# Four row buffers in the routing stage, shared tiles ahead of list tiles, and list results added into the output by DMA

**Trace summary.** The page is one execution under the profiler, slowest core; times in us unless marked ns, Lnnn a source line. Parts: engine busy times, 40 slices in busy tenths (PEclk is TensorE's granted clock), DMA queues, the critical chain, the costliest instruction groups (busy, mean ns, idle before and its releaser), DMA issues.

```text
span 1137.2 us, 27160 instructions
## 1 busy us (share of the span) xinstructions
PE 928.9 (82%) x5661; PEld 814.5 (72%) x5662; DVE 630.6 (55%) x2159; ACT 578.4 (51%) x1571; POOL 591.7 (52%) x981
## 2 busy tenths in 40 slices
PE   2575675575672269999999999999889999899996
PEld 2475565564562247888888888888768888788885
DVE  3586776776674323444444444444334444688886
ACT  3474464464461134555555555555445556455553
POOL 2227557657656724555545545445435554566654
PEclk9786766766765579999999999999999999999998
DMA  7855655644648375333343433334644331777775
GB/s 252 289 187 188 218 181 183 225 179 177 230 178 288 128 265 200 111 110 108 112 152 120 167 108 108 112 108 156 226 160 144 108 102 38 208 209 203 208 207 149
DMA packets 80562, 193.40 MB, mean 170 GB/s; under 512 B 14094, under 2 KB 51598, under 8 KB 76432
## 3 DMA queue, kind: packets, MB, share of 16 engines
q1 hardware_dynamic: 57872, 129.95, 36.8%
q0 software_dynamic: 21504, 61.90, 14.5%
q10 hardware_dynamic: 1152, 1.18, 0.3%
HBM read 103.43 MB, written 91.64 MB: 172 GB/s over the span
## 4 chain that ended last, share of the span: by engine, by line
PE 62%; DMA 11%; POOL 8%; DVE 8%; issue 6%; ACT 2%; SPq 2%; ACTq 0%; POOLq 0%; DVEq 0%
PE bank L1172 16%; PE bank L1173 15%; PE bank L1174 15%; POOL lists L497 8%; PE bank L1154 5%; PE bank L1190 5%; DMA lists<-ring,pos 5%; DMA ring<-split_w 2%; DMA xs<-lists 2%; PE bank L1128 2%; PE bank L1120 1%; DVE ring L729 1%; PE bank L1110 1%; ACT ring L636 1%; DMA ring<-routed 1%
## 5 line engine op out<-in xcount | busy, mean ns | idle before, releaser
L522 POOL DMA_INDIRECT routed<-ysb,dest x208 | 204.4, 983 | 267.6 <-issue 222.3
L497 POOL DMA_INDIRECT lists<-ring,pos x192 | 192.6, 1003 | 132.1 <-DVE pos L932 76.4
L669 ACT ACTIVATE hTh<-bank 128x256 fp32r<-128x256 f32 x272 | 104.5, 384 | 257.8 <-PE bank L1190 257.8
L1005 DVE TENSOR_TENSOR hTl<-bank,hTh 128x256 fp32r<-128x256 f32 x272 | 115.1, 423 | 209.5 <-ACT hTh L669 209.0
L1172 PE MATMUL bank<-ring,xTh 128*128 x416 | 184.5, 444 | 1.6 <-issue 1.5
L999 DVE TENSOR_TENSOR xTl<-bank,xTh 128x256 fp32r<-128x256 f32 x272 | 114.8, 422 | 113.6 <-ACT xTh L664 111.7
L1173 PE MATMUL bank<-ring,xTl 128*128 x416 | 166.4, 400 | 0.0
L1174 PE MATMUL bank<-ring,xTh 128*128 x416 | 165.1, 397 | 0.0
L664 ACT ACTIVATE xTh<-bank 128x256 fp32r<-128x256 f32 x272 | 104.5, 384 | 96.2 <-PE bank L1154 96.2
L1172 PE MATMUL bank<-ring,hTh 128*128 x416 | 134.5, 323 | 0.0
L533 POOL TENSOR_TENSOR ring<-ring 128x256 f32<-128x256 f32 x128 | 99.2, 776 | 64.1 <-DMA ring<-routed 59.1
(11 more groups left out here) (146 smaller groups left out, 1977.4 us busy)
## 6 DMA issues: line engine op xcount, KB each, us to landing
xs<-lists SPq DMA_DIRECT2D x208, 144.0 KB
split_w<-ring SPq DMA_DIRECT2D x16, 1536.0 KB, 6.1
ring<-split_w SPq DMA_DIRECT2D x16, 1536.0 KB
ring<-routed SPq DMA_DIRECT2D x64, 384.0 KB, 3.9
ring<-in_weights SPq DMA_DIRECT2D x17, 768.0 KB, 8.1
X<-in_x POOLq DMA_DIRECT2D x16, 512.0 KB, 4.8
out<-X SPq DMA_DIRECT2D x64, 128.0 KB, 3.7
routed<-ysb,dest POOLq DMA_INDIRECT x208
```

The lines of the kernel that those rows point to most:

```text
L497: nc.gpsimd.indirect_dma_start(out=lists, out_offset=bass.IndirectOffsetOnAxis(ap=pos[p][:, i:i + 1], axis=0), in_=x2[p][:, j, :], in_offs ...
L522: nc.gpsimd.indirect_dma_start(out=routed, out_offset=bass.IndirectOffsetOnAxis(ap=dest[u][:, 0:1], axis=0), in_=ysb[u % 4][:], in_offset= ...
L669: nc.scalar.activation(hTh[:, u % 2].rearrange("p k t -> p (k t)"), p_hT[u % 2][:, 0:FF], ACT.Copy).then_inc(s_hh, 1)
L1005: nc.vector.tensor_tensor(hTl[:, u % 2].rearrange("p k t -> p (k t)"), p_hT[u % 2][:, 0:FF], hTh[:, u % 2].rearrange("p k t -> p (k t)").b ...
```

**Starting point.**

- time, median of 3 runs: 1140.22 us (1137.39 to 1140.91)
- span of the profiled execution: 1137.2 us
- TensorE / VectorE / ScalarE / GpSimd busy: 928.9 / 630.6 / 578.4 / 591.7 us
- TensorE busy, 100 to 300 us: 130.59 of 200 us, granted clock 0.66 and 0.70
- TensorE busy, 560 to 700 us: 140.00 of 140 us, granted clock 1.00
- VectorE busy, 100 to 300 us: 142.60 of 200 us
- memory traffic: 103.43 MB read, 91.64 MB written

**Task.**

```python
def reference(x, adj, W, a, gate_w, expert_bias, shared_gate_up, shared_down, expert_gate_up, expert_down):
    # x: 64 x 128 x 256 float32, adj: 128 x 128; 16 experts, top 3, d_ff 256
    X = layernorm(x)
    h = X @ W                                            # 256 -> 128
    e = leaky_relu(h @ a[0] + swapaxes(h @ a[1], 1, 2), 0.2)
    alpha = softmax(e + -1e9 * (1 - adj))
    x = x + concatenate([alpha @ h, h], axis=-1)
    xf = layernorm(x).reshape(-1, 256)                   # 8192 tokens
    shared_out = swiglu(xf @ shared_gate_up.T) @ shared_down.T
    affinity = sigmoid(xf @ gate_w.T)
    _, sel = top_k(affinity + expert_bias, 3)
    sel_aff = take_along_axis(affinity, sel, axis=1)
    gating = sel_aff / (sel_aff.sum(-1, keepdims=True) + 1e-9)
    expert_out = every expert's swiglu MLP of xf
    routed_out = einsum('tk,tkd->td', gating, the selected rows of expert_out)
    return x + (shared_out + routed_out).reshape(x.shape)
```

**Modification.** The routing marks the three best by replacing them in the scores and comparing, and sorts the places instead of building one-hot rows; the mask is added in a TensorE product; a row carries its token number, written by GpSimd. The normalized rows have four buffers, the list tiles eight. SyncE loads x. The 64 shared tiles run first and store their rows to the output; list tiles follow, and each result is added into the output rows by an accumulating indirect DMA. Because tokens repeat across experts, the first scatter of an expert waits until those of the earlier experts have landed (a fifth row of the table holds that start). The output gets one more tile, which takes the padded rows and is cut off. The loops of the first half are unrolled. The core of the diff:

```diff
-        x2 = [in_slot(3, i * GS * ROW, GS, ROW) for i in range(2)]
+        x2 = [in_slot(2 + i // 2, (i % 2) * GS * ROW, GS, ROW) for i in range(XB)]      # XB = 4
-        xs = [sb(f"xs_{i}", [P, ROW], F32) for i in range(4)]
+        xs = [sb(f"xs_{i}", [P, ROW], F32) for i in range(8)]
-        ysb = [sb(f"ysb_{i}", [P, D], F32) for i in range(4)]
-        yr = ring[:, 0].rearrange("p h c -> p (h c)").bitcast(F32).rearrange("p (u c) -> p u c", u=4)
+        ysb = [X1[:, i] for i in range(8)]
...
         def each_tile(body):
+            return "shared" if 0 <= j + lag < TILES else "list" if TILES <= j + lag < TOTAL else None
...
 @block.sync
+            load_x(0, 0)
+            load_expert(0)
+            load_expert(1)
+            for i in range(XB):
+                sp.wait_ge(s_scat[i], 16 * GROUP_SCATTERS * (GROUPS // XB))
+            load_expert(2)
...
+                if kind(j, in_a, -3) == "shared":
+                    sp.wait_ge(s_fin, j - 2)
+                    sp.dma_start(out[bass.ds(j - 3, 1)].squeeze(0), X1[:, bass.ds(j - 3, 1)].squeeze(1))...
...
 @block.gpsimd
+            def token_numbers(a, p):
+                wait(pool, s_scat[a % XB], 16 * GROUP_SCATTERS * (a // XB))
+                nc.gpsimd.tensor_copy(x2[a % XB][:, :, TAG].bitcast(I32),
+                                      cs[:, C_TOK + GS * a:C_TOK + GS * a + GS].bitcast(I32)).then_inc(s_tok, 1)
-            stages(pool, (2, add_h), (0, scatter))
+            stages((2, add_h), (0, token_numbers), (0, scatter))
-            def add_routed(t, u, r0):
...
+            def scatter_y(j, u, r):
+                start = pool.value_load(table[0:1, 4, bass.ds(j - TILES, 1)], min_val=0, max_val=SLOTS)
+                landed = [in_register(pool, (start + (3 - i)) // 4 * 16 + 16) for i in range(4)]
+                one = in_register(pool, 16 * (r - TILES // 4) + 16)
+                ready = in_register(pool, j - TILES + 1)
+                pool.wait_ge(s_const, 16 * CONSTS)
+                for i in range(4):
+                    pool.wait_ge(s_ys[i], one if i == u % 4 else landed[i])
+                pool.wait_ge(s_y, ready)
+                pool.wait_ge(s_dest, ready)
                 nc.gpsimd.indirect_dma_start(
-                    out=routed, out_offset=bass.IndirectOffsetOnAxis(ap=dest[u][:, 0:1], axis=0),
-                    in_=ysb[u % 4][:], in_offset=None, bounds_check=TOKENS * TOP - 1,
-                    oob_is_err=False).then_inc(s_ys[u % 4], 16)
+                    out=out_rows, out_offset=bass.IndirectOffsetOnAxis(ap=dest[u][:, 0:1], axis=0),
+                    in_=ysb[u], in_offset=None, compute_op=ALU.add).then_inc(s_ys[u % 4], 16)
...
 @block.scalar
             def norm2(b, p):
                 act.wait_ge(s_x1[8], b + 1)
-                wait(act, s_scat[p], 16 * GROUP_SCATTERS * r)
+                wait(act, s_scat[b % XB], 16 * GROUP_SCATTERS * (b // XB))
...
 @block.vector
-                    last = nc.vector.max_index(topi[:, j], top8[:, j], score[:, j])
+                    last = nc.vector.match_replace(rest[:, j], top8[:, j], score[:, j], -HUGE)
+                    nc.vector.tensor_tensor(taken[:], rest[:, :, 0:E], score[:, :, 0:E], ALU.not_equal)...
+                nc.vector.tensor_tensor(place1[:], p_rk.rearrange("p (j e) -> p j e", j=GS), taken[:], ALU.mult)...
+                    last = nc.vector.max(pos8[:, j], place1[:, j])
+                nc.vector.tensor_scalar(pos[a % XB][:], pos8[:, :, 0:TOP], -1.0, None, ALU.add).then_inc(s_pos, 1)
...
+            def take_dest(j, u, r, e):
+                dve.wait_ge(s_xl[u], 16 * ((r - TILES // 4) // 2) + 16)
+                nc.vector.tensor_copy(dest[u][:], xs[u][:, TAG:TAG + 1].bitcast(I32))
+                nc.vector.tensor_copy(gate_j[u][:], xs[u][:, bass.ds(e + GATE, 1)]).then_inc(s_dest, 1)
...
-                nc.vector.tensor_tensor(xt, yr[:, u % 4, 0:D], xt, ALU.add).then_inc(s_fin, 1)
...
 @block.tensor
+                nc.tensor.matmul(p_n[:].rearrange("p (j n) -> p j n", j=GS), ident_b[:],
+                                 mask_b[:].unsqueeze(1).to_broadcast([P, GS, P]), start=True, stop=False)
```

More of the change, by code:

```diff
@@ L125, in build @@
         shared = sb("shared", [P, 2, WX], F32R)
-        table = sb("table", [1, 4, 2 * P], I32)
+        table = sb("table", [1, 5, 2 * P], I32)
         counts_i = sb("counts_i", [1, E], I32)
@@ L160, in build @@
-        sel = sb("sel", [P, GS, E], F32)
-        den = sb("den", [P, 3, GS], F32)
+        den = sb("den", [P, 2, GS], F32)
         before = sb("before", [P, 2, E], BF16)
         newly = sb("newly", [P, E], F32)
-        rankb = sb("rankb", [P, GS, E], F32)
-        posf = sb("posf", [P, GS, TOP], F32)
-        pos = [sb(f"pos_{i}", [P, GS * TOP], I32) for i in range(2)]
+        pos = [sb(f"pos_{i}", [P, GS, TOP], I32) for i in range(XB)]
         def in_slot(slot, at0, *shape):
             size = math.prod(shape)
-            assert at0 + size <= 2 * WX
-            flat = ring[:, EARLY + slot].rearrange("p h c -> p (h c)").bitcast(F32)[:, at0:at0 + size]
+            assert slot >= 2 and at0 + size <= 2 * WX
+            flat = ring[:, slot].rearrange("p h c -> p (h c)").bitcast(F32)[:, at0:at0 + size]
@@ L184, in build @@
[L184 to L188 removed]
+        x2 = [in_slot(2 + i // 2, (i % 2) * GS * ROW, GS, ROW) for i in range(XB)]
+        xn1 = in_slot(4, 0, 2 * GS, D).rearrange("p (i j) d -> p i j d", i=2)
@@ new lines, in build @@
+        xnT = in_slot(4, 2 * GS * D, KD, GS * P)
+        att = in_slot(5, 0, GS, P)
+        prob = in_slot(5, GS * P, GS, P)
+        probT = in_slot(5, 2 * GS * P, GS, P)
+        x2T = in_slot(5, 3 * GS * P, KD, GS * P)
+        wts = in_slot(5, (3 + KD) * GS * P, D)
+        wst = in_slot(6, 0, WX)
+        adj_i = in_slot(7, 0, P).bitcast(I32)
+        ez, aff1, aff, place1 = (in_slot(7, P + i * GS * E, GS, E) for i in range(4))
+        score, rest = (in_slot(7, 3 * P + i * GS * (E + BIG), GS, E + BIG) for i in range(2))
@@ L191, in build @@
+        top8, pos8 = (in_slot(7, 5 * P + i * GS * 8, GS, 8) for i in range(2))
+        sel = in_slot(7, 6 * P, GS, E + 1)
+        hsb = in_slot(6, WX, 2 * GS, O + 2).rearrange("p (i j) d -> p i j d", i=2)
         cnt = sb("cnt", [P, E], F32)
@@ L226, in build @@
         s_const = sem("const_loaded")
-        s_x = [sem(f"x_loaded{i}") for i in range(2)]
+        s_x = [sem(f"x_loaded{i}") for i in range(GROUPS)]
         s_wa = sem("wa_product")
@@ L243, in build @@
         s_slope = sem("scores_sloped")
-        s_att = [sem(f"attention_step{i}") for i in range(3)]
+        s_leaky = sem("scores_leaky")
+        s_max = sem("scores_max")
         s_exp = sem("prob_ready")
@@ L255, in build @@
         s_ez = sem("exp_logits")
-        s_rt = [sem(f"route_step{i}") for i in range(13)]
-        s_rk = sem("ranks")
-        s_pos = [sem(f"position_step{i}") for i in range(4)]
-        s_scat = [sem(f"scattered{i}") for i in range(2)]
+        s_aff1 = sem("affinity_under_one")
+        s_aff = sem("affinity")
+        s_score = sem("scores")
+        s_top = sem("top_scores")
+        s_rest = sem("top_replaced")
+        s_taken = sem("experts_taken")
+        s_sel = sem("taken_summed")
+        s_den = sem("gate_sums")
+        s_rden = sem("gate_scales")
+        s_gates = sem("gates_ready")
+        s_rk = sem("ranks")
+        s_place = sem("places_of_taken")
+        s_pos8 = sem("places_sorted")
+        s_pos = sem("positions_ready")
+        s_tok = sem("token_numbers")
+        s_scat = [sem(f"scattered{i}") for i in range(XB)]
         s_cnt = sem("counts")
@@ L262, in build @@
         s_rows = sem("table_rows")
-        s_pad_spare = sem("padded_spare")
-        s_pad = [sem(f"padded_{i}") for i in ("sp", "act")]
-        s_xl = [sem(f"list_tile_loaded{i}") for i in range(4)]
+        s_pad = sem("lists_padded")
+        s_xl = [sem(f"list_tile_loaded{i}") for i in range(8)]
         s_w = sem("expert_weights_loaded")
@@ L279, in build @@
         s_dest = sem("dest_ready")
-        s_ys = [sem(f"result_scattered{i}") for i in range(4)]
-        s_yl = [sem(f"routed_loaded{i}") for i in range(4)]
-        s_acc = sem("routed_added")
+        s_ys = [sem(f"result_added{i}") for i in range(4)]
         s_fin = sem("tile_finished")
-        s_store = sem("stored")
+        s_store = [sem(f"stored_{i}") for i in ("first", "rest")]
         CONSTS = 7
         xg = x.rearrange("(g j) p d -> g p j d", j=GS)
[L289 to L327, removed]
@@ L329, in stages @@
-        def stages(eng, *parts):
-            def step(n, p, r):
+        def stages(*parts):
+            for n in range(-4, GROUPS):
                 for lag, part in parts:
[L333 to L336, removed]
+                    if 0 <= n + lag < GROUPS:
+                        part(n + lag, (n + lag) % 2)
         DRAIN = 3
[L340 to L355, removed]
@@ L357, in kind, with each_tile, each @@
-        def kind(j, in_b, lag):
```

(261 more changed lines are left out.)

440 lines of the change are left out of this document (177 added, 263 removed).

**Predicted.** The prediction took GpSimd's scatters to bound the first half and TensorE the second: 336 us to the start, 693 us for 272 tiles and 8 us for the end make 1037 us, range 1010 to 1085.

**Outcome.** Change in run time: -5.7%.

The changed kernel takes 1073.84 us (median of 4 runs, 1073.23 to 1077.52) beside 1138.81 us before: a ratio of 0.9428, 95% interval 0.9394 to 0.9461. That is inside the forecast range and 37 us above the forecast of 1037 us. The profiled execution has a span of 1071.6 us.

What follows compares the result with a forecast made beforehand.

Steps and rivals of the forecast that it cites:

- the row buffers set the pace of the first half: First half: with four row buffers the wait for scatters' landing, 8.10 us after issue, falls away; 17.7 us a group, not 21.2.
- GpSimd remains: First half: GpSimd's own 17.38 us a group, plus about 0.3 us for token numbers, stays as the pace.
- the shared tiles ahead cover the handover to the lists: Start of second half: 64 shared tiles hide last scatters and pads; table ready near 334 us, start about 95 us earlier.
- the positions of the last two groups: End of first half: they follow about 10 and 22 us behind group 13's scatter train, which starts near 305 us.
- TensorE as the only limit of the second half: Second half: TensorE sets the pace at 2.55 us a tile, so 272 tiles take 693 us.
- 8 us for the end: End of kernel: 8 us for the last result, its scatter and landing.
- The prediction's strongest way to slower: List stage: accumulating scatters holding 3.3 us a tile exceed TensorE's pace by 156 us, about 1193 us; slower 0.09.

**Why the prediction was right, and where a step of it missed.**

The kernel takes 1073.84 us instead of 1138.81 because its second half starts 102.5 us earlier, 44.5 us of them by the four row buffers, and it gives 36.9 us of them back (spans of the two profiles: 1071.6 and 1137.2 us). The forecast, 1037 us, had the direction and a range that held; the second half was sized wrong.

**Right: the row buffers set the pace of the first half, and GpSimd remains.** The forecast was that GpSimd's scatters would no longer wait for positions that wait for the landing of earlier scatters, and that a group would take GpSimd's own 17.7 us. In the changed kernel a group takes 17.9 us; before, two took 42.33 us. With two buffers put back and all else kept, two groups took 40.7 us and the kernel 1118.30 us instead of 1073.84: 44.5 us of the gain are the buffers.

**Right: the shared tiles ahead cover the handover to the lists.** The forecast had the table near 334 us and the second half starting about 95 us earlier. The table was there at 327.96 us and the first product at 328.44, 102.5 us earlier than before. It came ahead of the forecast because the first scatter started at 68.76 us and not near 75, and the positions of the last two groups were there 5.2 and 17.9 us behind the start of group 13's scatters, 302.00 us, and not 10 and 22. Of the 102.5 us, 44.5 us are the buffers, 37.3 us the gap between table and first product (from 393.17 to 430.93 before, 0.5 us after), and 20.7 us the earlier table that stays with two buffers (372.42 against 393.17). The last two shares are read from traces; neither the order nor the routing was put back alone.

**Wrong: TensorE as the only limit of the second half, 272 tiles in 693 us and 8 us for the end.** From the first product, 328.44 us, to the start of the last one, 1046.65 us, it took 718.2 us, and 25.0 us from there to the end at 1071.6. That is 25 us and 17 us more than forecast; the start, 7.6 us ahead of the forecast, takes some of it back, and 1037 us becomes 1071.6. That early start was luck: from 336 us the same second half would have ended, as an estimate, at 1079 us. In the 718.2 us TensorE was busy for 700.6 and idle for 17.6, of which 16.7 are waits for the split operands of a tile. Most of the 7.6 us by which 700.6 exceeds 693 goes with a lower granted clock in two places. It was 0.59 from 328.44 to 335 us, after 0.50, the lower of its two levels, 1.2 GHz, from 300 us on, where TensorE was busy 10.4 of 29 us; and it was 0.92 and 0.83 in the two stretches of 20 us from 880 to 920. Busy time in these stretches, times what the clock lacked to 1.00, gives an estimate of 2.7 and 4.0 us.

**The main cause of what was given back is the wait for landing at each change of list, paid in full where lists are short.** The first scatter of a list waits until all earlier lists' scatters have landed, since tokens repeat; a step is 4.6 us (3.7 us from a scatter's start to its landing, the 1.55 us of issue within, and 0.9 us to the next start), against 2.55 us of TensorE for a tile. A long list wins that back, 0.7 us a tile at GpSimd's 1.86 us. In this data 9 of 16 lists have one tile, most of them with other short ones beside them, and five padding tiles, which all add to the same padding rows, end the run. Eight of those nine lists hold no token: their tiles too add only to the padding rows, and no run left them out. So the eight tiles of buffering ran out between 850 and 985 us, where all of TensorE's 16.7 us of waits for the split operands of the next tile lie. Its granted clock, 1.00 up to 880 us and again from 920 us on, was 0.92 from 880 to 900 us and 0.83 from 900 to 920 us. At the end six scatters each started behind the landing of the one before. When every list tile added into rows of its own, with the waits gone and the accumulating scatter kept, the kernel took 1043.68 us, 30.2 us less, and none of the 16.7 us was left. When the five padding tiles were left out, it took 1050.04 us, 23.8 us less.

**Part of it may be the weight loads.** Five scatters between 865 and 942 us landed 6.2 to 8.1 us after their start and not 3.7, and each started within 1.8 us of the issue of a 1536 KB load of weights. Behind the first four of them lie 10.0 of TensorE's 16.7 us. The loads alone make no such wait: with rows of its own for every tile they ran too, and none was left. How much the longer landings cost is open, since no run kept the waits and moved the loads.

**The prediction's strongest way to slower named both halves of this, the accumulating scatter and the landing of one list before the next, and priced them wrongly.** It took the scatter for a pace, 3.3 us for each of 208 tiles, which would have made 1193 us. The pace was no limit: with 1550 ns of issue a scatter, TensorE was busy 140.00 of 140 us in the long lists. The landing was the price, and only at changes of list and at padding tiles: with plain writes in place of the adding ones and all waits kept, the kernel took 1049.80 us, and a step 3.3 us. The Trainium skill, page "DMA: Bandwidth & Descriptors", section "Rules for kernel authors", says why the waits can't just be dropped: an accumulate reads its destination and writes it later, and a write by another DMA in between is lost, so one waits for the earlier DMA's semaphore. No run here removed a wait between scatters that share rows.

**What to carry to other kernels.**

Where conflicting scatter-adds have to wait for one another, count the conflicts in the data, and price each one by the time from one scatter's start to its landing, less what the other engines need for the work in between; averages over long groups hide runs of short ones. Leave padding out, which here was worth 23.8 us for five tiles at the end. Padding rows of their own for each tile, no tile for an empty group, and short groups between long ones might help for the same reason; no run here tried them. A ring of buffers between compute and a scatter should be deep enough to cover the time to landing: four buffers in place of two were worth 44.5 us here.

**What the runs showed that was not expected.**

An accumulating scatter of 128 rows of 1 KB issues in 1550 ns where the plain one to the same rows takes 971, and lands 3.7 us after its start where the plain one takes 2.4. The Trainium skill, page "DMA: Bandwidth & Descriptors", section "Anatomy of one DMA — SWDGE (gpsimd) path", fits 2.0 us and bytes by 436 GB/s to one DMA issued by GpSimd; for 128 KB that gives an estimate of 2.3 us. The plain write, at 2.40 to 2.53 us, is near it, and the accumulating one, at 3.7 us, is not. An accumulating scatter also holds the DMA engines longer: between 560 and 700 us their share was 0.69 at 121 GB/s, against 0.38 at the same 121 GB/s with plain writes in its place. GpSimd's queue moved 7.2 MB in that stretch in both, with 7905 packets where it accumulated and 2640 where it wrote.

Landing is longer still beside weight loads: the scatters at 865.07 and 886.94 us took 7.13 and 8.09 us, and those at 895.88 and 902.97 us 6.16 and 6.30 us. In the DMA view of the changed kernel from 860 to 920 us, five loads of 1536 KB of weights lie in these 60 us, where several lists begin close together; four of their issues on SyncE's queue (start, us) stand beside these scatters:

```profile
issues: line engine op xcount, KB each, median us to landing
ring<-split_w SPq DMA_DIRECT2D x5, 1536.0 KB
```

```profile
864.57 0.35 SPq L380 DMA_DIRECT2D ring<-split_w  x1
...
887.64 0.35 SPq L380 DMA_DIRECT2D ring<-split_w  x1
...
894.49 0.35 SPq L380 DMA_DIRECT2D ring<-split_w  x1
...
901.22 0.35 SPq L380 DMA_DIRECT2D ring<-split_w  x1
```

With rows of its own for every tile, the chain that ended last has two of these loads and a list load behind each other, and TensorE's longest gap in the lists, 2.7 us, is there, waiting for that list load.

```profile
890.20 6.62 DMA ring<-split_w
897.08 6.85 DMA ring<-split_w
905.67 6.70 DMA xs<-lists
```
